# One shared exponential factor in the attention quotient, the row mean from ScalarE's accumulating pass, and the neighbour check once per batch

**Profile.** How to read it: one execution, slowest core, us unless ns; L and a number is a source line. 1 busy time by engine, 2 the same in 40 slices (tenths; PEclk the granted TensorE clock), 3 DMA queues, 4 the chain that set the end, 5 groups by cost and what they waited for, 6 DMA issues and landing times. The chain is left out here.

```text
span 5022.5 us, 142022 instructions
## 1 busy us (share of the span) xinstructions
PE 3457.1 (69%) x56348; PEld 3093.5 (62%) x56348; DVE 4116.7 (82%) x9952; ACT 2925.7 (58%) x7058; POOL 3131.2 (62%) x3204
## 2 busy tenths in 40 slices
PE   1223336777687777778587776777577776887898
PEld 0112126766576766677477766677577765776798
DVE  4666678888988889888988889888988888888666
ACT  3323225666666666666666666666666666665776
POOL 3556676776577766777677766767667766776000
PEclk9555558999799988999799987999799987988899
DMA  6677667777677776787677776777667776776221
GB/s 186 191 195 197 188 194 183 192 205 194 162 187 194 198 194 176 202 201 192 159 198 196 202 194 176 198 189 197 171 183 195 201 195 181 190 200 148 69 74 32
DMA packets 427900, 901.29 MB, mean 179 GB/s; under 512 B 77401, under 2 KB 242914, under 8 KB 427234
## 3 DMA queue, kind: packets, MB, share of 16 engines
q0 software_dynamic: 153600, 419.64, 39.3%
q1 hardware_dynamic: 273634, 472.57, 28.6%
HBM read 757.15 MB, written 134.75 MB: 178 GB/s over the span
## 5 line engine op out<-in xcount | busy, mean ns | idle before, releaser
L524 POOL DMA_INDIRECT gath<-table,idx x3200 | 3131.0, 978 | 1492.9 <-issue 944.4
L1100 ACT ACTIVATE rb<-srcb,kd 128x512 bf16<-128x512 f32 x2048 | 1430.5, 717 | 1237.5 <-DVE gt L709 1213.8
L953 PE MATMUL acc<-val,gt 128*128 128x130 bf16 x24576 | 1784.0, 234 | 143.7 <-DVE gt L709 128.9
L591 DVE TENSOR_REDUCE part<-gath 128x128 f32<-128x1536 f32 (+1 forms) x512 | 1478.3, 2888 | 386.1 <-DMA gath<-table,idx 371.1
L953 PEld LDWEIGHTS acc<-val,gt 128*128 128x128 bf16 x24576 | 1629.0, 105 | 243.0 <-DVE gt L709 160.4
L709 DVE TENSOR_TENSOR gt<-rb,maskq 128x512 bf16<-128x512 bf16 x2048 | 850.4, 418 | 101.8 <-ACT rb L1100 51.4
L969 PE MATMUL macc<-val,maskq 128*128 128x65 bf16 x24576 | 863.2, 196 | 35.6 <-issue 32.3
L969 PEld LDWEIGHTS macc<-val,maskq 128*128 128x128 bf16 x24576 | 827.1, 99 | 39.3 <-issue 39.1
L887 PE MATMUL tps<-identb,mask_h 128*128 128x128 bf16 x2048 | 181.5, 240 | 419.0 <-ACT mask_h L1021 418.6
L887 PEld LDWEIGHTS tps<-identb,mask_h 128*128 128x128 bf16 x2048 | 140.1, 108 | 449.0 <-ACT mask_h L1021 435.4
L876 PE MATMUL cps<-ident,hx 128*128 128x128 f32 x256 | 68.8, 361 | 338.2 <-ACT eT L1054 221.0
(11 more groups left out here) (134 smaller groups left out, 3911.1 us busy)
## 6 DMA issues: line engine op xcount, KB each, us to landing
adj_h<-adj SPq DMA_DIRECT2D x256, 512.0 KB
maskT_d<-mT SPq DMA_DIRECT2D x128, 512.0 KB
maskq<-maskT_d SPq DMA_DIRECT2D x128, 512.0 KB
gath<-table,idx POOLq DMA_INDIRECT x3200
srcb<-src_d SPq DMA_DIRECT2D x128, 256.0 KB
hp_d<-hps SPq DMA_DIRECT2D x128, 130.0 KB
hpl<-hp_d SPq DMA_DIRECT2D x128, 130.0 KB, 4.5
hq<-hp_d SPq DMA_DIRECT2D x32, 520.0 KB
```

The costliest lines, as they stand in the source:

```text
L524: pool.indirect_dma_start(out=gath[g][:, i, :], out_offset=None, in_=table[0:(b + 1) * ROWS], in_offset=bass.IndirectOffsetOnAxis(ap=idx[k ...
L591: v.tensor_reduce(part[:, g, c], gath[g][:, :, c].rearrange("p s c -> p c s"), AX_X, ALU.max)\
L953: ins = mm(o, gt[n % D][:, t * P:(t + 1) * P], val[:, jt * H + h, part, :], start=(jt == 0 and part == 0 and t % 2 == 0), stop=(jt == NT - ...
L1100: a.activation(rb[n % DR][:], srcb[h % 2][:], ACT.Relu, bias=kd[b % 2][:, jt, h:h + 1], scale=BIG).then_inc(relu_ok, 1)
```

**Timings so far.**

| what | value |
|---|---|
| time, median of 3 runs | 5020.77 us (5017.56 to 5023.78) |
| the profiled execution: its own time | 5026.68 us |
| the profiled execution: span | 5022.5 us |
| DVE (VectorE) busy | 4116.7 us (82%) |
| PE (TensorE) busy, weight loads beside it | 3457.1 us (69%), 3093.5 us (62%) |
| POOL (GpSimd) busy | 3131.2 us (62%) |
| ACT (ScalarE) busy | 2925.7 us (58%) |
| granted TensorE clock, mean | 0.851 |

**Task.**

```python
# layer 0: the 25 first neighbours of each row, their elementwise maximum, one dense layer
vals, idx = top_k(where(adj != 0, -arange(N), -inf), 25)
agg = max over the valid neighbours of h[idx]          # and 0, where a row has <= 25 neighbours
x = x + relu(concat(h, agg) @ W + b)
# layer 1: 4 heads of 64 channels
hp = einsum('bnd,hde->bhne', h, W)
weight[i, j] = leaky_relu(e_src[i] + e_dst[j], 0.01)   # where adj[i, j] == 1, else -1e9
dst = softmax(weight) @ hp + bias
out = relu(dst) + hp
out = (out - mean(out)) / sqrt(var(out) + eps) * gamma + beta
x = x + out
```

**Patch.** The numerator and denominator of a row's attention are sums over neighbours in two branches of the leaky ReLU. Before, one sum was multiplied by `eA`, the other by `eA1`, two exponentials for the negative and the positive part of an argument. After, only the first is multiplied, by the one factor `ratio`, whose argument is clamped to plus or minus 70. The negated row mean comes straight out of ScalarE's accumulating pass (scale -1/E) and no VectorE instruction follows it, except in the last 16 units. The running minimum `degmin` over all tiles is replaced by four small instructions per batch on the counts in `chk`. The pieces of `unit_rows` that follow move up by one place.

```diff
-                            top.done(v.max(eight, cand[:]))
+                            free(dve, idx_ok, k)
+                            top.done(v.max(eight, cand[:]))
...
-                        if k == 0:
-                            top.done(v.tensor_copy(degmin[:], c32[:, 0:1]))
-                        else:
-                            top.done(v.tensor_tensor(degmin[:], degmin[:], c32[:, 0:1], ALU.min))
...
-                        link(v.tensor_scalar(tmpp[:], tmpn[:], 0.0, None, ALU.max))
-                        v.tensor_scalar(tmpn[:], tmpn[:], 0.0, None, ALU.min).then_inc(exp_in, 1)
+                        v.tensor_scalar(tmpn[:], tmpn[:], -FAR, FAR, ALU.max, ALU.min).then_inc(exp_in, 1)
...
                     elif piece == 2:
                         dve.wait_ge(acc_used, u + 1)
-                        rows.done(v.tensor_tensor(f0[:], f0[:], each(eA1[b % 2][:, t4, h], E + 1), ALU.mult))
+                        rows.done(v.tensor_tensor(f0[:], f0[:], graw[:], ALU.add))
                     elif piece == 3:
-                        rows.done(v.tensor_tensor(f0[:], f0[:], graw[:], ALU.add))
...
+                        free(dve, unit_done, u)
+                        rows.done(v.tensor_tensor(f1[:], f0[:, :, 0:E], each(rden[:]), ALU.mult))
...
-                    elif piece == 9:
+                    elif piece == 8:
                         if tail:
                             dve.wait_ge(hq_used, u + 1)
-                            link(v.tensor_reduce(msum[:], f1[:], AX_X, ALU.add))
-                        else:
-                            dve.wait_ge(msum_ok, (u + 1) * Q)
-                        v.tensor_scalar(negm[:], msum[:], -1.0 / E, None, ALU.mult).then_inc(negm_ok, 1)
+                            link(v.tensor_reduce(negm[:], f1[:], AX_X, ALU.add))
+                            v.tensor_scalar(negm[:], negm[:], -1.0 / E, None, ALU.mult).then_inc(negm_ok, Q)
...
-                ROWS_AT = {4: (0, 1), 5: (2, 3), 6: (4, 5), 7: (6, 7), 8: (8, None), 12: (9, None)}
+                ROWS_AT = {4: (0, 1), 5: (2, 3), 6: (4, 5), 7: (6, 7), 12: (8, None)}
...
                 def whole_checks(b):
-                    if b == B - 1:
-                        top.ready()
-                        link(v.tensor_scalar(degmin[:], degmin[:], 0.0, None, ALU.is_gt))
-                        link(v.tensor_tensor(good[:, 1:2], good[:, 1:2], degmin[:], ALU.min))
                     dve.wait_ge(mT_ok, 2 * (b + 1) * NT)
+                    both = chk[b % 2][:, 0, :].rearrange("p (k f) -> p k f", f=2)
+                    link(v.tensor_tensor(deg[:], both[:, :, 0], both[:, :, 1], ALU.add))
+                    link(v.tensor_reduce(gtmp[:, 0:1], deg[:], AX_X, ALU.min))
+                    link(v.tensor_scalar(gtmp[:, 0:1], gtmp[:, 0:1], float(N), None, ALU.is_gt))
+                    link(v.tensor_tensor(good[:, 1:2], good[:, 1:2], gtmp[:, 0:1], ALU.min))
...
-                        a.activation(eA[b % 2][:], tmpn[:], ACT.Exp, scale=1.0 - SLOPE).then_inc(exp_ok, 1)
-                        a.activation(eA1[b % 2][:], tmpp[:], ACT.Exp, scale=SLOPE - 1.0).then_inc(exp_ok, 1)
+                        a.activation(ratio[b % 2][:], tmpn[:], ACT.Exp, scale=1.0 - SLOPE).then_inc(exp_ok, 1)
...
                     for t in range(Q):
-                        a.activation(f0[:, t, 0:E], f1[:, t, :], ACT.Identity, accum_out=msum[:, t:t + 1]).then_inc(msum_ok, 1)
+                        a.activation(f0[:, t, 0:E], f1[:, t, :], ACT.Identity, scale=-1.0 / E,
+                                     accum_out=negm[:, t:t + 1]).then_inc(negm_ok, 1)
...
-                    act.wait_ge(negm_ok, u + 1)
+                    act.wait_ge(negm_ok, (u + 1) * Q)
```

More of the change, by code:

```diff
@@ L47 @@
 RANGE = 60.0
+FAR = 70.0
 Q = 4
@@ L162, in graph_layers @@
         gtmp = sb("gtmp", [P, H])
-        degmin = sb("degmin", [P, 1])
+        deg = sb("deg", [P, NT])
         chk = [sb(f"chk{i}", [P, 2, 2 * NT]) for i in range(2)]
@@ L196, in graph_layers @@
         tmpn = sb("tmpn", [P, NT, H])
-        tmpp = sb("tmpp", [P, NT, H])
         negd = sb("negd", [P, NT, H])
         eBB = sb("eBB", [P, NT, H, 2])
-        eA = [sb(f"eA_{i}", [P, NT, H]) for i in range(2)]
-        eA1 = [sb(f"eA1_{i}", [P, NT, H]) for i in range(2)]
+        ratio = [sb(f"ratio{i}", [P, NT, H]) for i in range(2)]
         flat = sb("flat", [P, 3 * H * V])
@@ L218, in graph_layers @@
         rden = sb("rden", [P, Q])
-        msum = sb("msum", [P, Q])
         negm = sb("negm", [P, Q])
@@ L266, in graph_layers @@
         bytes_ok, acc_used, mraw_ok = sem("bytes_ok"), sem("acc_used"), sem("mraw_ok")
-        msum_ok, negm_ok, sq2_ok, nm2_ok, app_ok = (sem("msum_ok"), sem("negm_ok"), sem("sq2_ok"),
+        negm_ok, sq2_ok, nm2_ok, app_ok = (sem("negm_ok"), sem("sq2_ok"),
                                                            sem("nm2_ok"), sem("app_ok"))
@@ L665, in factors @@
                         dmx = over(dmax[:, 0:H], 1, [P, NT, H])
-                        free(dve, exp_ok, 4 * b)
+                        free(dve, exp_ok, 3 * b)
                         v.tensor_tensor(tmpz[:], d2, dmx, ALU.subtract).then_inc(exp_in, 1)
                         link(v.tensor_tensor(tmpn[:], s2, dmx, ALU.add))
-                        link(v.tensor_scalar(tmpp[:], tmpn[:], 0.0, None, ALU.max))
-                        v.tensor_scalar(tmpn[:], tmpn[:], 0.0, None, ALU.min).then_inc(exp_in, 1)
+                        v.tensor_scalar(tmpn[:], tmpn[:], -FAR, FAR, ALU.max, ALU.min).then_inc(exp_in, 1)
                     else:
@@ L689, in values @@
                         free(dve, val_ok, n - 2)
-                        dve.wait_ge(exp_ok, 4 * (n // NT + 1))
+                        dve.wait_ge(exp_ok, 3 * (n // NT + 1))
                         v.tensor_tensor(vt.rearrange("p h (i e) -> p h i e", i=2), over(hpl[n % 4][:], 2, [P, H, 2, E + 1]),
@@ L727, in unit_rows @@
                         dve.wait_ge(gt_used, (u + 1) * NT)
-                        rows.done(v.tensor_tensor(halves(graw[:]), gs[:, :, :, 0:E + 1], halves(each(eA[b % 2][:, t4, h], E + 1)),
+                        rows.done(v.tensor_tensor(halves(graw[:]), gs[:, :, :, 0:E + 1], halves(each(ratio[b % 2][:, t4, h], E + 1)),
                                                   ALU.mult))
@@ L734, in unit_rows @@
                         dve.wait_ge(acc_used, u + 1)
-                        rows.done(v.tensor_tensor(f0[:], f0[:], each(eA1[b % 2][:, t4, h], E + 1), ALU.mult))
+                        rows.done(v.tensor_tensor(f0[:], f0[:], graw[:], ALU.add))
                     elif piece == 3:
-                        rows.done(v.tensor_tensor(f0[:], f0[:], graw[:], ALU.add))
+                        rows.done(v.tensor_scalar(rden[:], f0[:, :, E], 1.0e-37, None, ALU.max))
                     elif piece == 4:
-                        rows.done(v.tensor_scalar(rden[:], f0[:, :, E], 1.0e-37, None, ALU.max))
+                        rows.done(v.reciprocal(rden[:], rden[:]))
                     elif piece == 5:
-                        rows.done(v.reciprocal(rden[:], rden[:]))
+                        free(dve, unit_done, u)
+                        rows.done(v.tensor_tensor(f1[:], f0[:, :, 0:E], each(rden[:]), ALU.mult))
                     elif piece == 6:
-                        rows.done(v.tensor_tensor(f1[:], f0[:, :, 0:E], each(rden[:]), ALU.mult))
+                        rows.done(v.tensor_tensor(f1[:], f1[:], over(bias_b[:, h, :], 1, [P, Q, E]), ALU.add))
                     elif piece == 7:
-                        rows.done(v.tensor_tensor(f1[:], f1[:], over(bias_b[:, h, :], 1, [P, Q, E]), ALU.add))
-                    elif piece == 8:
                         dve.wait_ge(hq_in, (q + 1) * 16)
```

**Effect.** Change in run time: +0.44%.

| what | before | after |
|---|---|---|
| time, median of 5 runs | 5023.78 us (5017.56 to 5030.51) | 5045.19 us (5041.84 to 5050.70) |
| ratio to the kernel before, 95% interval | | 1.0044 (1.0029 to 1.0058) |
| the same kernel, measured again beside one of the experiments | 5026.31 us (23 runs) | 5030.48 us (12 runs), ratio 1.0017 (1.0005 to 1.0029) |

The account below looks back on a forecast made before the run. VectorE, together with the gathers it feeds, was taken to bound the steady part. Savings of 19 us in ordinary steps and 22 us in others, together 41 us, less 6 us for checks, gave 4985 us, range 4940 to 5015 us.

Parts of the forecast that it names:

- The price of the removed work: Product about 0.42 us, negated mean and running minimum about 0.1 us each, plus the wait: some 1.0 us per step off VectorE.
- The loop of two steps, through the second group: Index to gathers landed 36.65 us, then 27.73 us to the next index but one: two steps, 32.2 us each.
- the scaling of the mean, its wait and the running minimum: Between index out and the second gathered group, where VectorE stands 2.15 us; removing them only lengthens the wait for gathers.
- the four instructions per batch: Small VectorE instructions that the change adds to each batch, priced at about 6 us in all.
- Only the product lies in the 27.73 us, and it counts half: Second group's maximum to next index: about 0.2 us saved per step, over some 90 of 112 steps, 19 us.
- the very step that the forecast read: Ordinary step before the change: index out at 2581.15, second gathered group at 2585.97, next index at 2613.70.
- the forecast's own rule of one half: In the loop of two steps, time taken off the 27.73 us counts half per step: product about 0.2 us.
- VectorE alone sets the pace and the whole 1.0 us counts: In the other steps of the 112, such as those that also make values: full saving per step, 22 us.
- The strongest way to the other side: Gathers starting earlier crowd other transfers, land later, hold VectorE 0.3 us longer per step; with added checks near 5040 us.

**Why the prediction was wrong.**

The forecast was 4985 us, with 4940 to 5015 us as its range. Measured were 5045.19 us, and 5030.48 us when the changed kernel was run again, against 5023.78 and 5026.31 us before.

**The main cause.** The steps are set by a loop through both engines: VectorE writes a tile's index (its 25 row numbers), GpSimd's gathers fetch the rows, and VectorE takes their maxima, a first group of 12 rows and later a second of 13, and goes on to the next indices. The second group of one tile comes just ahead of the first group of the next. The change took 0.91 us per step off VectorE, but hardly any of it off that loop. Of it, 0.67 us stood between writing an index and the wait for the second group of gathered rows, and that wait grew by the same 0.67 us, from 2.83 to 3.50 us. On the rest of VectorE's path, from the second group's first maximum to the next index, the product of 0.42 us was gone, and in the steps without a true wait for the first group on the way (over 0.3 us) the time fell only from 27.71 to 27.60 us (median). The instructions that moved up took its place, with some 0.2 us of idle time between the small one that now stands ahead of the first group's maximum and that maximum.

Three runs bear this out. With 46 us of useless work added to VectorE at the place of the removed scaling, the kernel took 5033.85 us, between the two times of the changed kernel. With the product, both exponentials and the old order put back alone, it took 5034.27 us. With one of the 25 gathers left out per tile and VectorE's work unchanged it took 4938.22 us: the gathers are in the loop.

**What was right.** The price of the removed work: 1.0 us per step was forecast, 0.91 us was measured. The loop of two steps, through the second group: it took 39.25 us before from an index to the end of that wait, in the ordinary steps (5 to 15 of their batch) that had it, and 28.08 us in the mean from there to the next index but one, together 33.7 us per step, against 33.60 us measured from index to index. That the scaling of the mean, its wait and the running minimum only lengthen a wait for gathers: with the row mean put back alone the kernel took 5034.85 us. That the four instructions per batch cost about 6 us: eight times 0.79 us is 6.3 us, and the kernel before with the check alone was 0.19% slower (0.06 to 0.31%), 8.1 us between the medians.

**The step that failed first.** "Only the product lies in the 27.73 us, and it counts half" took 0.42 us off the path from the second group's maximum to the next index, and valued that at 19 us. It came to about 0.1 us. In the very step that the forecast read, this path took 27.73 us before and 27.61 us after. The forecast took the product out and left all else in place, but the change also moves the following pieces up: ahead of the first group's maximum now stands an instruction of 0.22 us with 0.18 us of idle time behind it, where an add of 0.42 us had led straight into the maximum. With the product and the old order put back alone, the path was at 27.75 us (median) and the kernel no faster than the whole change, ratio 1.0022 (1.0012 to 1.0032) against 1.0044 or 1.0017. By the forecast's own rule of one half, 0.1 us is 0.05 us per step, some 5 us, no more than the added check costs.

A second wait lies on the same path, for the first group of the next tile, with a loop of one step. The step that the forecast read had no idle time there; 20 of 74 ordinary steps before had over 0.3 us, and 26 after. In those 20, 20.70 us went from an index to the end of that wait and 11.90 us from there to the next index; in the 26 after, 20.69 and 11.81 us. Work that is taken off ahead of this wait only makes it longer.

**The step that failed second.** "VectorE alone sets the pace and the whole 1.0 us counts" valued 22 steps at 22 us. In the first five steps of the batches, which also make values, VectorE's own time fell by 0.50 us per step and its idle time before gathered rows rose by 0.43 us (1.67 to 2.10 us, 31 steps). Waits for gathers were there before the change, over 0.3 us before the second group in 11 of the 31 steps, and the 0.2 us behind the moved-up instruction stand there as well, in 25 of 31 after. The forecast had named such steps without reading their waits. With some 5 us in place of 41 us, and 6 us of checks against them, its own sum comes out at no change.

**The strongest way to the other side** was gathers that start earlier and land later, which would end near 5040 us. That is close to the 5045.19 us measured first, but not for its reason: the landing did not move in any way that matters, 39.43 us from an index to the end of the wait for its second group before, 39.50 us after, in the steps that waited there. What made the kernel slower rather than equal is in part, it seems, the check per batch, whose price the forecast had but set against a saving of 41 us that did not come.

**What stays open.** The size of the loss: 1.0044 (1.0029 to 1.0058) and 1.0017 (1.0005 to 1.0029) are two measurements of the same kernel that barely touch. With one part put back each, the ratios were 1.0016, 1.0009 and 1.0022; if the parts add up, half their sum, 1.0024, is the whole change. Whether the row mean and the shared factor have a small loss of their own beside the check is inside these intervals. The traces do not settle where the loss lies: over the tiles from 20 to 126 a step took 35.48 us in the mean before, 35.60 us in the trace of the first measurement and 35.48 us in that of the second. From the last index to the end, where the last 16 units run, it was 431.7 us before and 437.4 and 437.2 us after, for a reason that no run shows. What work added or removed alone between the second group's maxima and the next index would cost or give was not tested either.

**What to carry to other kernels.**

An engine that is busy nine tenths of the time can still be one that waits: look at every wait in its loop, not at its largest, and ask of each instruction to be removed which wait comes next behind it. If that wait is for something that does not start earlier when the instruction goes, the saving will be found there again. Ask also what will stand in its place: here a product of 0.42 us went, smaller pieces moved up, and the path behind it got 0.1 us shorter. A cheap test before optimizing is to add work to the engine, or to take one unit of work from its supplier, but it tells only of the place where it is done: 46 us more on VectorE ahead of a wait cost nothing that could be measured, and one gather in 25 less gave 1.8% or more. And work that is moved out of a waiting loop into a place with little wait behind it, such as a batch's end, can cost more than it saves: four instructions of 0.79 us per batch replaced a running minimum whose removal gained nothing that could be measured.

**What the runs showed of the hardware.**

In these traces a gather of GpSimd often took longer when it started while VectorE ran an instruction that reads two tiles from SBUF. Over the 106 tiles from 20 to 125 before, gathers that had the `gt` product (128x512, two inputs) running 0.05 us after their start took 0.07 us longer in the mean than the usual 0.95 us (some 320 of them), those under a 128x520 product of two inputs 1.03 us in the median (54, some of them far longer), those under an eight-way maximum, a reduction or no instruction no longer at all (0.00 us). This is the timeline of both engines after, where the removed scaling lets the next `gt` product start 0.11 us ahead of a tile's second gather:

```profile
2657.28 0.94 POOL L522 DMA_INDIRECT gath<-table,idx  x1 [1.87 <-DVE idx L576]
2658.53 1.12 POOL L522 DMA_INDIRECT gath<-table,idx  x1 [0.31 <-issue]
2659.96 0.95 POOL L522 DMA_INDIRECT gath<-table,idx  x1 [0.30 <-issue]
```

```profile
2658.42 0.42 DVE L702 TENSOR_TENSOR gt<-rb,maskq 128x512 bf16<-128x512 bf16 x1
```

Of the 106 second gathers, 59 were over 1.1 us after the change and 1 before. The Trainium skill, "SBUF — State Buffer", section "Who interferes with whom", says that a VectorE instruction with two SBUF inputs contends with a GpSimd instruction that reads SBUF. The rows agree, with the numbers above, if the gather's use of its row numbers in `idx` is such a read, which no run tests. It is a true side effect of the change, 10 us of GpSimd's time in the second gathers of those tiles, but no run here showed it in the kernel's time. With a one-input reduction at the place of the removed scaling, 2 of the 106 second gathers were over 1.1 us, and all gathers of these tiles together took 2623.4 us, as after the change (2622.9 us; 2598.2 us before).
